# Layer 0 as four 64x64 float32 products per step instead of three split 128x128 products per pair

**Profile.** One profiled execution on the slowest core, in us unless ns is written; L12 is line 12 of the kernel. 1 busy time (PEld: TensorE's weight loads), 2 busy tenths in 40 slices (PEclk: granted clock), 3 DMA queues, 4 the chain that ended last, 5 costly groups with the idle time before them and its releaser, 6 DMA issues.

```text
span 679.6 us, 11745 instructions
## 1 busy us (share of the span) xinstructions
PE 666.4 (98%) x3579; PEld 570.7 (84%) x3579; DVE 506.5 (75%) x1523; ACT 345.6 (51%) x614; POOL 210.9 (31%) x454
## 2 busy tenths in 40 slices
PE   8999999999999999999999999999999999999994
PEld 7888888888888888888888888889888888988883
DVE  5935696868869686886959687695968869596886
ACT  4734445464454546455454745545464554545433
POOL 0222315151341515134151513316051432502122
PEclk9999999999999999999999999999999999999997
DMA  7301102011110201111020111102011110001002
GB/s 271 118 6 58 62 32 95 1 62 63 57 68 31 93 0 62 61 62 62 31 93 0 65 58 62 62 31 93 0 69 54 62 62 31 32 0 63 1 31 94
DMA packets 20406, 38.33 MB, mean 56 GB/s; under 512 B 1824, under 2 KB 1824, under 8 KB 20384
## 3 DMA queue, kind: packets, MB, share of 16 engines
q1 hardware_dynamic: 20384, 38.05, 15.1%
HBM read 21.27 MB, written 16.78 MB: 56 GB/s over the span
## 4 chain that ended last, share of the span: by engine, by line
PE 96%; DVE 1%; DMA 1%; ACT 1%; SPq 0%; issue 0%; POOL 0%; POOLq 0%; DVEq 0%
PE ring L357 58%; PE bank_p L377 13%; PE ring L475 4%; PE bank_x L318 3%; PE bank_p L318 3%; PE bank_r L421 3%; PE bank_k L421 3%; PE bank_pt L390 2%; PE bank_r L336 1%; PE bank_pt L336 1%; PE bank_k L336 1%; PE bank_r L397 1%; DMA w_raw<-in_L_gnn_W_lang_dram 1%; PE bank_pt L408 1%; PE bank_x L336 1%; PE bank_x L377 0%
## 5 line engine op out<-in xcount | busy, mean ns | idle before, releaser
L562 ACT ACTIVATE yT_hi<-ring 128x512 fp32r<-128x512 f32 x128 | 76.0, 594 | 109.7 <-PE ring L357 109.5
L357 PE MATMUL ring<-hT_hi,T_hi 128*128 128x512 f32 x320 | 129.2, 404 | 0.0
L357 PE MATMUL ring<-hT_hi,T_lo 128*128 128x512 f32 x320 | 125.3, 392 | 0.0
L357 PE MATMUL ring<-hT_lo,T_hi 128*128 128x512 f32 x320 | 124.8, 390 | 0.0
L777 DVE TENSOR_TENSOR yT_lo<-ring,yT_hi 128x512 fp32r<-128x512 f32 x128 | 87.5, 684 | 31.4 <-ACT yT_hi L562 31.4
L357 PE MATMUL ring<-M_hi,hT_hi 128*128 128x512 f32 x256 | 101.5, 396 | 0.0
L357 PE MATMUL ring<-M_hi,hT_lo 128*128 128x512 f32 x256 | 100.2, 392 | 0.0
L357 PE MATMUL ring<-M_lo,hT_hi 128*128 128x512 f32 x256 | 99.9, 390 | 0.0
L1084 POOL TENSOR_SCALAR z_ve<-z_mv 128x2 f32<-128x2 f32 x32 | 7.0, 219 | 264.8 <-DVE z_mv L873 260.1
L1077 POOL TENSOR_TENSOR x_lo<-x_sb,x_hi 128x512 fp32r<-128x512 f32 x60 | 75.8, 1298 | 22.3 <-ACT x_hi L562 22.3
L777 DVE TENSOR_TENSOR u_lo<-ring,u_hi 128x512 fp32r<-128x512 f32 x64 | 44.3, 692 | 49.1 <-ACT u_hi L562 49.0
(11 more groups left out here) (159 smaller groups left out, 1373.8 us busy)
## 6 DMA issues: line engine op xcount, KB each, us to landing
x_sb<-in_x_dram SPq DMA_DIRECT2D x15, 1024.0 KB, 5.4
out_dram<-o_sb SPq DMA_DIRECT2D x60, 256.0 KB, 2.0
x_sb<-in_x_dram SPq DMA_DIRECT2D x2, 512.0 KB, 5.4
w_raw<-in_L_gnn_W_lang_dram SPq DMA_DIRECT2D x1, 1024.0 KB, 6.6
o_sb<-in_L_gnn_W_grav_dram SPq DMA_DIRECT2D x1, 1024.0 KB, 9.5
h_sb<-in_L_gnn_W_V_dram SPq DMA_DIRECT2D x1, 1024.0 KB, 11.7
w_raw<-in_L_gnn_W_O_dram SPq DMA_DIRECT2D x1, 1024.0 KB, 8.3
out_dram<-x_sb SPq DMA_DIRECT2D x4, 256.0 KB, 2.0
```

The costliest lines, as they stand in the source:

```text
L357: last = pe.matmul(bank[:, :], a, b, start=n == 0, stop=n == len(terms) - 1)
L562: return act.activation(dst, src, ACT.Copy, scale=scale)
```

**Starting point.**

- time, median of 3: 680.79 us (680.76 to 680.83)
- profiled execution: 681.37 us, span 679.6 us
- PE busy: 666.4 us, 98% of the span
- DVE / ACT / POOL busy: 75% / 51% / 31%
- chain of waits, share of PE: 96%
- granted TensorE clock over the span: 0.994

**Computes.**

```python
# x: (128, 64, 512); adj: (64, 64), zeros and ones, symmetric; bias: (512,)
# layer 0
x = layernorm(x + (einsum('bnf,nm->bmf', x, adj * adj) + bias))
# layer 1, on h = x
z_l, z_g, v = h @ W_lang.T, h @ W_grav.T, h @ W_V.T
zn = z_l / max(norm(z_l), EPS)
A_l = max(einsum('bnd,bmd->bnm', zn, zn), 0) * (1 - I)
A_g = exp(-max(sq + sq.T - 2 * z_g @ z_g.T, 0) / (2 * exp(log_sigma)**2)) * (1 - I)
K = w_l * A_l*adj / rowsum(A_l*adj) + (1 - w_l) * A_g*adj / rowsum(A_g*adj)
out = layernorm(h + (K @ v) @ W_O.T)
```

**Modification.** A group's eight batches are laid out as four in the lower and four in the upper 64 partitions. Layer 0 is one plain float32 product per batch, 64x64 by 512 columns, and four of them stand at the four 64x64 places of the array, two row halves by two column halves; they fill both banks at once. The splits of x and of `mix` are gone. x has two buffers, a group is loaded by two transfers of 64 partitions, and a load waits for layer 0 of two groups before. The loops of TensorE's and SyncE's programs are unrolled.

```diff
-    x_v = x.rearrange("(g p b) n f -> g (b n) p f", p=NP, b=2)
-    out_v = out.rearrange("(g p b) n f -> g (b n) p f", p=NP, b=2)
+    x_v = x.rearrange("(g a t) n f -> g a n t f", a=2, t=NP)
+    out_v = out.rearrange("(g a h c) n f -> g a h (c n) f", a=2, h=2, c=2)
...
-        x_sb = sb("x_sb", [R, NP, D])
-        x_hi = sb("x_hi", [R, NP, D], fp32r)
-        x_lo = sb("x_lo", [R, NP, D], fp32r)
+        x_sb = [sb(f"x_sb{i}", [R, NP, D]) for i in range(2)]
...
         def _(sp):
-            sp.dma_start(x_sb[:, 0:2, :], x_v[0][:, 0:2, :]).then_inc(x0_loaded[0], 16)
+            def load_x(g, done, t=slice(0, NP)):
+                for a in range(2):
+                    sp.dma_start(x_sb[g % 2][a * N:(a + 1) * N, t, :], x_v[g][a][:, t, :]).then_inc(done, 16)
+
+            load_x(0, x0_loaded[0], slice(0, 2))
...
             def load(g):
 
-                sp.wait_ge(x_lo_done, NP * g)
-                sp.dma_start(x_sb[:, :, :], x_v[g]).then_inc(x_loaded, 16)
+                sp.wait_ge(l0_done, NP * g - NP)
+                load_x(g, x_loaded[g % 2])
...
-            with sp.Fori(1, NG - 2, 1) as g:
+            for g in range(1, NG - 2):
                 load(g + 2)
                 store(g - 1)
...
         def _(pe):
-            def layer0(g, p):
-                pe.wait_ge(x_lo_done, NP * g + p + 1)
-
-                if p >= 2:
-                    pe.wait_ge(y_added, NP * g + p - 1)
-                elif p == 1 and not (isinstance(g, int) and g < 2):
-                    pe.wait_ge(p_copied, 2 * g - 2)
-                bank = (bank_x, bank_p)[p % 2]
-                for n, (w, r) in enumerate(parts(mix_hi, mix_lo, x_hi, x_lo)):
-                    last = pe.matmul(bank[:, :], w[:, :], r[:, p, :], start=n == 0, stop=n == 2)
-                last.then_inc(l0_done, 1)
+            def layer0(g, h):
+
+                if g == 0:
+                    pe.wait_ge(x0_loaded[h], 32)
+                else:
+                    pe.wait_ge(x_loaded[g % 2], 32 * ((g + 1) // 2))
+
+                if h:
+                    pe.wait_ge(y_added, NP * g + 2)
+                elif g >= 2:
+                    pe.wait_ge(p_copied, 2 * g - 2)
+                for c in range(2):
+                    for a in range(2):
+                        rows, cols = slice(a * N, (a + 1) * N), slice(c * N, (c + 1) * N)
+                        last = pe.matmul((bank_x, bank_p)[a][cols, :], mix[rows, rows], x_sb[g % 2][rows, 2 * h + c, :],
+                                         start=True, stop=True, tile_position=(a * N, c * N))
+                last.then_inc(l0_done, 2)
...
                 layer0(g + 1, 0)
-                layer0(g + 1, 1)
                 project(g, par, 8)
                 if tail:
                     apply_k(g - 1, 2)
                     apply_k(g - 1, 3)
-                layer0(g + 1, 2)
-                layer0(g + 1, 3)
+                layer0(g + 1, 1)
                 project(g, par, 9)
...
-            with pe.Fori(2, NG - 2, 2) as g:
+            for g in range(2, NG - 2, 2):
                 step(g, 0)
                 step(g + 1, 1)
...
         def _(act):
...
-                s = slice(2 * c, 2 * c + 2)
-                copy(x_hi[:, s, :], x_sb[:, s, :]).then_inc(x_hi_done, 1)
...
         def _(pool):
-            def split_x(g, p):
-                pool.wait_ge(x_hi_done, 2 * g + p // 2 - 1)
-                pool.tensor_tensor(x_lo[:, p, :], x_sb[:, p, :], x_hi[:, p, :], ALU.subtract).then_inc(x_lo_done, 1)
```

More of the change, by code:

```diff
@@ L79, in bass_two_layer_graph_resnorm @@
         mix = sb("mix", [R, R])
-        mix_hi = sb("mix_hi", [R, R], fp32r)
-        mix_lo = sb("mix_lo", [R, R], fp32r)
         bias_bc = sb("bias_bc", [R, D])
@@ L185, in bass_two_layer_graph_resnorm @@
         x0_loaded = [sem(f"x0_loaded{c}") for c in range(2)]
[L186 to L189, removed]
+        x_loaded = [sem(f"x_loaded{i}") for i in range(2)]
         l0_done = sem("l0_done")
@@ L247, in out_rows @@
         def out_rows(g):
-            return x_sb if isinstance(g, int) and g == NG - 1 else o_sb
+            return x_sb[0] if isinstance(g, int) and g == NG - 1 else o_sb
         def kt_bank(g):
@@ L271, in _ @@
             sp.dma_start(bias_bc[:, :], bias.partition_broadcast(R)).then_inc(bias_loaded, 16)
-            sp.dma_start(x_sb[:, 2:4, :], x_v[0][:, 2:4, :]).then_inc(x0_loaded[1], 16)
+            load_x(0, x0_loaded[1], slice(2, 4))
             sp.dma_start(gates[:, 0:1], gate_logit.partition_broadcast(R)).then_inc(gates_loaded, 16)
@@ L279, in _ @@
             sp.dma_start(w_raw[0][:, :, :], w_o.rearrange("(c p) d -> p c d", p=R)).then_inc(w_loaded[3], 16)
-            sp.wait_ge(x_lo_done, NP)
-            sp.dma_start(x_sb[:, :, :], x_v[1]).then_inc(x_loaded, 16)
+            load_x(1, x_loaded[1])
             def load(g):
-                sp.wait_ge(x_lo_done, NP * g)
-                sp.dma_start(x_sb[:, :, :], x_v[g]).then_inc(x_loaded, 16)
+                sp.wait_ge(l0_done, NP * g - NP)
+                load_x(g, x_loaded[g % 2])
             def store(g):
@@ L294, in store @@
                         sp.wait_ge(o_ready, NP * g + p + 1)
-                    sp.dma_start(out_v[g][:, p, :], out_rows(g)[:, p, :]).then_inc(stored[p], 16)
+                    sp.dma_start(out_v[g][p % 2][p // 2], out_rows(g)[:, p, :]).then_inc(stored[p], 16)
             load(2)
-            with sp.Fori(1, NG - 2, 1) as g:
+            for g in range(1, NG - 2):
                 load(g + 2)
@@ L483, in _ @@
                 pe.transpose(bank_r[:, 0:R], ident[:, :], ident[:, :])
-            pe.wait_ge(mix_steps, 5)
+            pe.wait_ge(mix_steps, 3)
             for s in (L, G):
-                layer0(0, 2 * s)
-                layer0(0, 2 * s + 1)
+                layer0(0, s)
                 for i in range(DC):
@@ L615, in normalise_out, with step @@
                                bias=z_nb[:, p:p + 1]).then_inc(o_ready, 1)
-            def step(g, par, tail=True, ahead=True):
+            def step(g, par, tail=True):
                 hi_proj(g, 0)
@@ L646, in step @@
                     normalise_out(g - 1, 3)
-                if ahead:
-                    split_x(g + 2, 0)
-                    split_x(g + 2, 1)
                 hi_proj(g, 10)
@@ L675, in hi_row @@
                 last.then_inc(setup_hi, 1)
-            split_x0(0)
             hi_weight(0)
-            split_x0(1)
             act.wait_ge(gates_loaded, 32)
@@ L704, in _ @@
             hi_value(M_hi, 3 * DC)
-            split_x(1, 0)
-            split_x(1, 1)
             step(0, 0, tail=False)
@@ L712, in _ @@
                 step(g + 1, 1)
-            step(NG - 2, 0, ahead=False)
+            step(NG - 2, 0)
             g = NG - 1
@@ L938, in _ @@
             dve.tensor_tensor(mix[:, :], mix[:, :], ident[:, :], ALU.add).then_inc(mix_steps, 1)
[L939 to L942, removed]
             def lo_weight(i, first, end):
@@ L1111, in columns, with step @@
                                    ALU.mult).then_inc(floors_ready, 1)
-            def step(g, tail=True, ahead=True):
+            def step(g, tail=True):
                 if tail:
@@ L1119, in step @@
                     scale_y(g + 1, q)
-                if ahead:
-                    for p in range(NP):
-                        split_x(g + 2, p)
                 columns(g, 0)
@@ L1135, in _ @@
                 scale_y(0, q)
-            for p in range(NP):
-                split_x(1, p)
             step(0, tail=False)
@@ L1142, in _ @@
                 step(g)
-            step(NG - 2, ahead=False)
+            step(NG - 2)
             g = NG - 1
```

**Outcome.** The kernel needs nearly the same time, 0.41% less.

| | before | after |
|---|---|---|
| median of 14 runs | 680.81 us | 677.85 us |
| profiled execution | 681.37 us, span 679.6 us | 680.26 us, span 678.1 us |
| PE / DVE / ACT / POOL busy | 98 / 75 / 51 / 31% | 98 / 74 / 46 / 20% |

The changed kernel is faster: ratio 0.9959, 95% interval 0.9948 to 0.9971, that is 2.96 us or 0.4%. The forecast was 8.5 us, so the direction was right and the size 2.9 times too large. By setup this text means the stretch from the start to the last transposes of h of group 0, in which the weights are loaded and most products of weights are made.

What follows compares the result with a forecast made beforehand. TensorE was taken as the limit; layer 0 falling from 2.89 to 2.2 us per group over 15.5 groups gave 10.7 us less, taken as 8.5, so 672.3 us, range 665 to 697.

Steps and rivals of the forecast that it cites:

- TensorE sets the time, and nothing else that the change frees counts: Steady stretch: TensorE busy 42.00 of 42.00 us, so freed ScalarE and GpSimd work and the second x buffer lie off the path.
- The four places work at once: Layer 0, each place of a step: the four float32 products overlap fully and take 0.79 us together.
- The strongest way to the other side: Layer 0: only two products run at once, 1.9 us a place, 3.8 a group, about 695 us; slower given 0.30.
- A float32 product costs twice what float32 transposes of as many columns do, 0.79 us: Layer 0 product of 512 columns: twice the transposes' 0.40 us, since both operands need two parts; estimated at 0.79 us.
- Two borders at 0.3 us together: Each place of layer 0: two changes of form and of tiling, estimated to add 0.3 us together.
- The saving of 0.69 us per group: Layer 0 on TensorE: 2.89 us per group falls to 2.2, over 15.5 groups 10.7 us less.
- The two new places: Layer 0 after the change: 0.79 us of products plus 0.3 us of borders, 1.1 us each, 2.2 per group.
- Taking 8.5 us for 10.7: Whole kernel: the summed gain of 10.7 us cut to 8.5, since changes of tiling may drain the array for longer.
- The setup stays as it was: Start of the kernel: no cost entered; only group 0's first half, run while weights load, was left out of the gain.

Runs made afterwards that it cites:

- four variants of the setup: Changed kernel with 40 or 54 warm-up transposes instead of 27 (677.27, 677.30 us), or ScalarE issuing one first x transfer, alone or with 42 transposes (676.91, 677.01 us).

**Why the direction was right and the size wrong.**

**The main cause.** The time fell by 2.96 us, not by 8.5, because a group of eight batches saves 0.32 us on TensorE and not 0.69, and because the setup lost part of that again. Layer 0 on TensorE got cheaper at all because four 64x64 float32 products run at once. With the four issued twice a group grew by 1.68 us, 0.84 us per four products, and on the whole array, without tiles, the same work in plain float32 took 1.71 us per place (a group has two places). The split products took 1.40 us in the second place of a step. The changed place takes 1.21 us: 0.84 us of products and 0.37 us that only the tiled form pays. A group went from 39.48 to 39.17 us.

**TensorE sets the time, and nothing else that the change frees counts.** Held in the steady stretch. TensorE was busy for 42.00 of 42.00 us before and after, while GpSimd lost 76 us and ScalarE 31 us of work.

**The four places work at once.** Held: their starts lie within 0.02 us. The strongest way to the other side, pairs that don't overlap, would have made a place about 1.9 us; it didn't occur.

**A float32 product costs twice what float32 transposes of as many columns do, 0.79 us.** Nearly held: 0.84 us. The transposes' pace was 0.40 us for 512 columns, and the product leaves two records 0.43 us apart. The Trainium skill, "FP8 and Floating Point Precision", section "TensorE Precision Notes", states four passes for true float32. The trace is in line with it: 0.84 us is 3.7 times the 0.23 us at which products of float32r parts with as many columns follow each other.

**Two borders at 0.3 us together.** Too low: 0.37 us. Two plain float32 products on the whole array took 1.71 us with their starts 0.85 us apart, which leaves no such rest. So it isn't the change to plain float32 but the change of tiling. The Trainium skill, "TensorEngine Tiling (Array Packing)", section "Key Properties", says that a change of tiling mode drains TensorE. The trace is in line with it on the way in: 0.32 us lie between the starts of the last full product and the first tiled one, where 0.23 us lie ahead of a float32 product on the whole array. The 0.33 us behind the first full product that follows are no sign of it by themselves, as 0.31 us stand there behind float32 transposes too, without a change of tiling.

**The saving of 0.69 us per group.** This term failed: it measured 0.32 us, or 4.8 us over the groups instead of 10.7. The two new places were put at 1.1 us each, 2.2 us, and took 1.30 and 1.21 us, 2.51 us. Of these 0.31 us, 0.22 are products and borders that were sized too low. The other 0.09 us are paid in the first place, where transposes stand ahead of it: they were counted in its old price of 1.49 us and not in the new one. The last 0.06 us or so of the shortfall are spread over the step and have no row of their own. Taking 8.5 us for 10.7, for tiling that might cost more, covered less than half of it.

**The setup stays as it was.** This was taken at nothing without a word, and it failed. Splitting x's load by halves of the partitions made two issues of 0.7 us out of one of 0.44, and the weights behind them were issued 1.0 to 1.3 us later. In the profiled execution TensorE idled 3.00 us instead of 1.61 before the first weight product, the granted clock was 0.66 over 10 to 20 us instead of 1.00, and the setup ended 3.34 us late: 0.95 us by the later start and 2.39 us behind it. With 27 more warm-up transposes, which only keep TensorE at work ahead of layer 0, the idle stretch was 0.47 us, the clock stayed at 1.00, and the setup ended 0.62 us late; in that execution the weights also landed 0.8 us sooner.

**The account.** From profile to profile: 4.84 us less from the end of the setup on, 3.34 us more in the setup, and 0.39 us more between span and measured time, together 1.11 us less (681.37 to 680.26). By medians the gain was 2.96 us. The part from the end of the setup on took 643.71 to 643.76 us in the changed kernel and its four variants of the setup, so it hardly varies; of the kernel before there is one trace. The time outside the span was 2.05 us in the median of the changed kernel's executions and 1.79 us before. So 4.84 - 2.96 - 0.25 leaves about 1.6 us for the setup of a usual run, worked out as a rest and not measured by itself.

The granted clock recorded for each whole execution shows what this rest is made of. Seven of the 14 executions of the changed kernel have a clock of 0.995 to 0.997, like the 20 executions of the kernel before that were timed beside the experiments, and took 676.99 to 677.50 us. Five have 0.992 or 0.993 and took 678.19 to 678.68 us. Two have 0.991 and took 680.26 and 681.22 us; the profiled one, with its long stretch at 1.2 GHz, is the first of these. So in half of the executions no cost of the clock is to be seen, and those with a lower clock took about 1 us more in five cases and 3 to 4 us more in two; weights that landed later, which also lengthens the idle stretch, may be part of that. The fast half has a median of 677.27 us, which leaves about 1.05 us for its setup, as much as the weights were issued late (0.99 us); that the two are the same is likely and not shown. What the 0.25 us outside the span are stays open. The longer, unrolled programs were not undone and are one thing that could lie behind it.

**What to carry to other kernels.**

Price small products packed on the array as the products plus one change of tiling per place: here 0.84 + 0.37 us. By these numbers a place with half the columns would take 0.42 + 0.37 us, an estimate, and would have lost against 0.7 us of split products. Put all tiled work that can wait together, since a second set in the same place cost 0.84 us and no second change. When a load is cut into more transfers, look at what is issued behind them at the start: one extra issue moved the weights by 1 us, and in about half of the executions the clock was lower too. A median that lies between two groups of executions is better read together with the clock of each.

**What the runs showed that was not expected.**

- The first transfers of x, with 64 partitions each, took SyncE 0.70 us apiece to issue, and the one of 128 partitions with twice the bytes 0.44 us.
- In eight traces the granted clock fell to 1.2 GHz in the setup where TensorE idled 2.36, 3.00 (twice) and 6.03 us before the first weight product (the last with the tiled products twice), and did not where it idled 0.47, 0.52, 1.61 and 1.92 us (the last on the whole array with plain float32). In two of the four the fall came within the idle stretch, and in two it came 1.0 and 1.3 us after the products had begun again.
- The changed kernel's times spread from 676.99 to 681.22 us, where 13 of 14 of the kernel before lie within 0.44 us. The landing of `w_lang` varied too: issued at 3.44 us in five traces, it landed 5.8, 6.0, 6.6, 7.0 and, with the tiled products twice, 8.9 us later, and the first weight product started at 10.63, 10.84, 11.44, 11.88 and 13.77 us. Why is not known.
